# A three-layer decoder kernel: the expert layer rewritten from a loop over batches into one pipeline over pairs of tiles

### What is the reference?

```python
# x: (4, 1024, 256) f32. Three layers; the change touches only the last half of the third.
x = _layernorm(x + _L0_attn_ref(x, ...))
...
x = _layernorm(x + _L0_xattn_ref(x, ctx_768, ...))
...
x = _layernorm(x + _L0_ffn_ref(x, ...))
...
# inside _L0_ffn_ref: B, S, E = 4, 1024, 256; 8 experts; TOP_K = 2
attn_out = ctx @ out_proj_w.T + out_proj_b
x1 = _layer_norm(x + attn_out, ln1_w, ln1_b)
gates = jax.nn.softmax(x1 @ gate_w.T + gate_b, axis=-1)
_, top_idx = jax.lax.top_k(gates, TOP_K)
top_gates = jnp.take_along_axis(gates, top_idx, axis=-1)
expert_outputs = jnp.einsum('bsd,efd->bsef', x1, expert_w) + expert_b[None, None]
sel = jnp.take_along_axis(expert_outputs, top_idx[..., None], axis=2)
moe_out = jnp.sum(sel * top_gates[..., None], axis=2)
return _layer_norm(x1 + moe_out, ln2_w, ln2_b)
```

### Which lines change?

The loop is gone; 16 pairs of tiles run through one unrolled program, with activations of whole batches double buffered (`x1`, `xn` have two buffers each, and the copies out of staging tiles are gone). Work for four tiles (a "quad") is made during the quad before: transposes of its two pairs and its logits during the even pair, its gates during the odd one. The logits have the gate weights stationary and 512 token columns moving; ACT adds the gate bias on the way out, and four small transposes bring them back to token rows. The expert bias is a product of gates and biases in fp32r with three parts stacked over 24 rows; ACT copies it out and GpSimd adds it to `x1` into `acc` before the first expert adds to it. Both normalisations move from DVE to ACT as scale and shift; GpSimd takes the affine work of every pair. The experts' PSUM ring has five banks instead of six. No transposes or logits of a further batch are made behind the last one.

The diff, cut to its core (the old bodies of the other engines are left out where the new ones stand):

```diff
--- before.py
+++ after.py
@@ -1743,326 +1743,433 @@
...
+PAIRS4 = B * NT // 2
+EXPERT_RING = 5
+HALVES = NE // 2
+UNITS4 = 2 * HALVES
+W2 = 2 * P
+QUADS4, W4 = PAIRS4 // 2, 4 * P
+STACK = 3 * NE
+XT_RING = 2
+
+
...
-        x1s, xns = sb("x1s", [P, NT, C]), sb("xns", [P, NT, C])
-        out_st = keep.sem("out_st")
+        eb = sb("eb", [STACK, C], F32R)
+        gb, ln2w, ln2b = sb("gb", [NE, 1]), sb("ln2w", [P, C]), sb("ln2b", [P, C])
+        ident, nhalf, number = sb("ident", [P, P]), sb("nhalf", [P, 2]), sb("number", [P, NE])
+        x1, xn = [sb(f"x1{i}", [P, NT, C]) for i in range(2)], [sb(f"xn{i}", [P, NT, C]) for i in range(2)]
...
-            groups = [(c, k) for c in range(CHUNKS) for k in range(CT)]
-            EP = NE // 2
-
-
...
+            xT = [s.sb(f"xT{i}", [P, XT_RING, CT, W4], F32R) for i in range(2)]
+            acc, bias = s.sb("acc", [P, NT // 2, 2, C]), s.sb("bias", [P, 2, 2, C])
+            lT = s.sb("lT", [NE, W4])
+            ex, gate, kept = (s.sb(n, [P, 2, 4, NE]) for n in ("ex", "gate", "kept"))
+            idxf, top, chosen = s.sb("idxf", [P, 4, NE]), s.sb("top", [P, 4, NE]), s.sb("chosen", [P, 4, NE])
+            matches = s.sb("matches", [P, 4, 2, NE])
+            idx = s.sb("idx", [P, 4, NE], U32)
+            gsum, ginv = s.sb("gsum", [P, 4]), s.sb("ginv", [P, 4])
+            gate3 = s.sb("gate3", [P, 4, 3, NE], F32R)
+            gT = s.sb("gT", [STACK, 2, W4], F32R)
+            KINDS = ("moe", "out")
+            stats, mv, veps, rstd, shift = ({k: s.sb(f"{n}_{k}", [P, 2, 2, *tail]) for k in KINDS}
+                                            for n, tail in (("stats", (6,)), ("mv", (2,)), ("veps", ()), ("rstd", ()), ("shift", ())))
+            psE = [s.ps(f"psE{i}", [P, 2, C]) for i in range(EXPERT_RING)]
+            psX, psG, psB = s.ps("psX", [P, CT, W2]), s.ps("psG", [P, 512]), s.ps("psB", [P, 2, C])
...
-            with nc.Fori(0, B) as b:
-                with nc.Block(no_gpsimd_drain=True) as block:
-                    @block.sync
-                    def _(sp):
-
-                        sp.wait_ge(x1_kept, 1)
-                        sp.dma_start(x1s[:, :, :], x1_in[bass.ts((b + 1) % B, T), :].rearrange("(n p) c -> p n c", p=P)).then_inc(next_in, 16)
-                        sp.wait_ge(xn_kept, 1)
-                        sp.dma_start(xns[:, :, :], x_prev[bass.ts((b + 1) % B, T), :].rearrange("(n p) c -> p n c", p=P)).then_inc(next_in, 16)
-                        for tt in range(NT // 2):
-                            sp.wait_ge(fin_done, 2 * tt + 2)
-                            sp.dma_start(out[bass.ds(b * T + 2 * tt * P, 2 * P), :].rearrange("(n p) c -> p n c", p=P),
-                                         acc[:, 2 * tt:2 * tt + 2, :]).then_inc(out_st, 16)
-                        sp.wait_ge(next_in, 32)
-
-                    @block.tensor
-                    def _(pe):
-                        def expert_pair(n):
-                            t, e = tile_pair(n)
-                            if n >= 6:
-                                before, pair = tile_pair(n - 6)
-                                pe.wait_ge(e_done, scaled_sum(before, 2 * pair + 1))
-                            for k in range(CT):
-                                last = mm3(nc, psE[n % 6][:, :, :], [z[:, k, t * P:(t + 1) * P] for z in xT],
-                                           [z[:, k, 2 * e * C:(2 * e + 2) * C] for z in We], k == 0, k == CT - 1)
-                            last.then_inc(e_ps, 1)
-
-                        for n in range(NT * EP):
-                            expert_pair(n)
-                            if n == 3:
-
-                                pe.wait_ge(gate_done, 1)
-                                for t in range(NT):
-                                    last = nc.tensor.transpose(psB[t // TPC][0:NE, t % TPC * P:(t % TPC + 1) * P], gate[:, t, :], ident[:, :])
-                                last.then_inc(gT_ps, 1)
-                            if n % (2 * EP) == 5:
-
-                                if n == 5:
-                                    pe.wait_ge(gT_done, 2)
-                                for t in (n // (2 * EP) * 2, n // (2 * EP) * 2 + 1):
-                                    if t >= 2:
-                                        pe.wait_ge(b_done, t - 1)
-                                    nc.tensor.matmul(psB[t % 2][:, 0:C], gT[:, t * P:(t + 1) * P], eb[:, :], start=True, stop=True).then_inc(b_ps, 1)
-
-                        pe.wait_ge(next_in, 32)
-                        pe.wait_ge(b_done, NT)
-                        transposes_and_logits(pe, True)
-
...
+                    def transposes(i):
+                        b, _ = tile_of(i, 0)
+                        if i >= 1:
+                            pe.wait_ge(lo_done, i)
+                        if b > 0:
+                            pe.wait_ge(x_in[b % 2], loaded(b))
+                        for k in range(CT):
+                            for z in range(2):
+                                last = nc.tensor.transpose(psX[:, k, z * P:(z + 1) * P], x1[b % 2][:, tile_of(i, z)[1], k * P:(k + 1) * P], ident[:, :])
+                        last.then_inc(t_ps, 1)
+
+                    def logits(g):
+                        pe.wait_ge(lo_done, 2 * g + 2)
+                        if g >= 1:
+                            pe.wait_ge(gT_done, g)
+                        for k in range(CT):
+                            last = mm3(nc, psG[0:NE, :], [a[:, k, :] for a in Wg], [a[:, g % XT_RING, k, :] for a in xT], k == 0, k == CT - 1)
+                        last.then_inc(g_ps, 1)
+
+                    def logits_back(g):
+                        pe.wait_ge(lT_done, g + 1)
+                        for t in range(4):
+                            last = nc.tensor.transpose(psG[:, t * NE:(t + 1) * NE], lT[:, t * P:(t + 1) * P], ident[0:NE, 0:NE])
+                        last.then_inc(back_ps, 1)
+
+                    def gates_across(g):
+                        pe.wait_ge(g3_lo, g + 1)
+                        for t in range(4):
+                            last = nc.tensor.transpose(psG[0:STACK, t * P:(t + 1) * P],
+                                                       gate3[:, t, :, :].bitcast(F32).rearrange("p s e -> p (s e)"), ident[:, :])
+                        last.then_inc(gT_ps, 1)
+
+                    def biases(i):
+                        pe.wait_ge(gT_done, i // 2 + 1)
+                        if i >= 1:
+                            pe.wait_ge(b_done, i)
+                        for z in range(2):
+                            last = nc.tensor.matmul(psB[:, z, :], gT[:, i // 2 % 2, columns(i, z)], eb[:, :], start=True, stop=True)
+                        last.then_inc(b_ps, 1)
+
+                    def expert_unit(i, u):
+                        n, (half, z) = i * UNITS4 + u, divmod(u, 2)
+                        if n >= EXPERT_RING:
+                            j, v = divmod(n - EXPERT_RING, UNITS4)
+                            pe.wait_ge(e_done, summed(j, 2 * (v // 2) + 1, v % 2))
+                        for k in range(CT):
+                            last = mm3(nc, psE[n % EXPERT_RING][:, :, :], [a[:, i // 2 % XT_RING, k, columns(i, z)] for a in xT],
+                                       [a[:, k, 2 * half * C:(2 * half + 2) * C] for a in We], k == 0, k == CT - 1)
+                        last.then_inc(e_ps, 1)
+
+                    for i in range(2):
+                        transposes(i)
+                    logits(0)
+                    logits_back(0)
+                    for i in range(PAIRS4):
+                        g, odd = divmod(i, 2)
+                        ahead = g + 1 < QUADS4
+                        for u in range(UNITS4):
+                            expert_unit(i, u)
+                            if i == 0 and u == 1:
+                                gates_across(0)
+                            if i == 0 and u == 2:
+                                biases(0)
+                            if not odd and u in (0, 2) and ahead:
+                                transposes(2 * g + 2 + u // 2)
+                            if not odd and u == 3:
+                                biases(i + 1)
+                            if not odd and u == 5 and ahead:
+                                logits(g + 1)
+                            if not odd and u == 7 and ahead:
+                                logits_back(g + 1)
+                            if odd and u == 4 and ahead:
+                                gates_across(g + 1)
+                            if odd and u == 6 and ahead:
+                                biases(i + 1)
 
                 @block.scalar
                 def _(act):
+                    def high(i):
+                        act.wait_ge(t_ps, i + 1)
+                        if i >= 2 * XT_RING:
+                            act.wait_ge(e_ps, UNITS4 * (i - 2 * XT_RING + 1))
```

(248 more changed lines are left out.)

221 lines of the change are left out of this document (25 added, 196 removed).

### What does the profiler show before the change?

How to read it: one execution, slowest core, us unless ns; L and a number is a source line. 1 busy time by engine, 2 the same in 40 slices (tenths; PEclk the granted TensorE clock), 3 DMA queues, 4 the chain that set the end, 5 groups by cost and what they waited for, 6 DMA issues and landing times. The chain is left out here.

```text
span 2392.4 us, 37016 instructions
## 1 busy us (share of the span) xinstructions
PE 2100.4 (88%) x13428; PEld 1598.5 (67%) x13428; DVE 1519.5 (64%) x3321; ACT 1118.9 (47%) x1996; POOL 311.2 (13%) x410
## 2 busy tenths in 40 slices
PE   8677787999999999999936999998999998398888
PEld 7566674888888888888824454554555554277777
DVE  1666664677676776767734665765775684367777
ACT  0333332787776876867701454454554556100000
POOL 0001100000000000000011012122030020223333
PEclk9788897999999999999966899998998998688888
DMA  4111103000000000000023213122221320211110
GB/s 137 36 53 53 53 9 103 7 10 19 1 19 1 19 19 1 10 1 10 10 78 53 45 28 54 28 63 46 36 46 30 52 46 2 94 40 48 53 53 18
DMA packets 72678, 88.47 MB, mean 37 GB/s; under 512 B 15240, under 2 KB 63440, under 8 KB 72272
## 3 DMA queue, kind: packets, MB, share of 16 engines
q1 hardware_dynamic: 71392, 85.74, 14.3%
q10 hardware_dynamic: 1136, 0.73, 0.1%
HBM read 44.22 MB, written 16.78 MB: 25 GB/s over the span
## 5 line engine op out<-in xcount | busy, mean ns | idle before, releaser
L1701 DVE TENSOR_REDUCE soft_mx<-soft_bank 128x1 f32<-128x512 f32 (+3 forms) x640 | 373.5, 629 | 154.4 <-PE soft_bank L1456 116.8
L1598 ACT ACTIVATE soft_pT<-soft_psS 128x1024 f32<-128x1024 f32 (+3 forms) x384 | 303.8, 812 | 187.9 <-PE soft_psS L1488 153.4
L970 DVE TENSOR_TENSOR attn_pT<-attn_ring,attn_pT 128x512 fp32r<-128x512 f32 (+1 forms) x320 | 218.4, 683 | 134.1 <-ACT attn_pT L900 134.0
L1448 PE MATMUL soft_bank<-keep_ks,soft_qs 48*128 48x512 f32 (+3 forms) x768 | 240.5, 438 | 38.7 <-DMA keep_ks<-soft_qk 18.6
L900 ACT ACTIVATE attn_pT<-attn_ring 128x512 fp32r<-128x512 f32 (+1 forms) x320 | 194.2, 607 | 135.6 <-PE attn_ring L848 68.7
L948 DVE TENSOR_REDUCE attn_nmax<-attn_psS 128x1 f32<-128x616 f32 x256 | 203.5, 796 | 55.8 <-PE attn_psS L83 54.1
L1482 PE MATMUL soft_psS<-soft_qs,keep_ks 49*128 49x512 f32 (+3 forms) x768 | 213.2, 424 | 22.5 <-DMA soft_qs<-soft_mT 14.0
L1448 PEld LDWEIGHTS soft_bank<-keep_ks,soft_qs 48*128 48x128 f32 x768 | 111.9, 197 | 162.1 <-DVE soft_mx L1701 77.0
L890 ACT ACTIVATE attn_prob<-attn_prob,attn_rinv 128x616 f32<-128x616 f32 x256 | 203.6, 831 | 0.0
L881 ACT ACTIVATE attn_prob<-attn_psS,attn_nmax 128x616 f32<-128x616 f32 x256 | 200.2, 786 | 5.6 <-DVE attn_nmax L948 5.0
L848 PE MATMUL attn_ring<-keep_ident,attn_prob 128*128 128x128 f32 (+1 forms) x1280 | 191.2, 272 | 1.0 <-DVE attn_pT L970 0.6
(11 more groups left out here) (281 smaller groups left out, 4500.9 us busy)
## 6 DMA issues: line engine op xcount, KB each, us to landing
soft_qs<-soft_qk SPq DMA_DIRECT2D x192, 64.0 KB, 2.3
keep_ks<-soft_qk SPq DMA_DIRECT2D x192, 64.0 KB, 2.4
keep_xT<-in_xT SPq DMA_DIRECT2D x5, 1024.0 KB, 5.9
keep_xs<-in_x SPq DMA_DIRECT2D x5, 1024.0 KB, 5.2
keep_xs<-x_layer SPq DMA_DIRECT2D x5, 1024.0 KB, 6.2
keep_x1s<-x_attended SPq DMA_DIRECT2D x5, 1024.0 KB, 5.6
keep_xns<-x_layer SPq DMA_DIRECT2D x5, 1024.0 KB, 8.0
fold_x_all<-in_x SPq DMA_DIRECT2D x4, 1024.0 KB, 13.5
```

Source lines behind the costliest of these rows:

```text
L970: nc.vector.tensor_tensor(pT[1][0:rows, g % PT_RING, :], ring[at["p", u, j] % RING][0:rows, :], pT[0][0:rows, g % PT_RING, :].bitcast(F32) ...
L1448: last = nc.tensor.matmul(ps[:, i * wd:(i + 1) * wd], qs[G % RING3][rows, z, t * P:(t + 1) * P], ks[G % RING3][rows, z, c * CHUNK:c * CHUN ...
L1598: nc.scalar.activation(pT[:, (2 * u + z) % 4, :, 0:wd], psS[z][:, :, 0:wd], ACT.Exp, scale=SCALE3).then_inc(exp_done, 1)
L1701: nc.vector.tensor_reduce(heads, bank[at[name] % RING3][:, 0:len(zs) * wd].rearrange("p (z w) -> p z w", w=wd), X, ALU.max).then_inc(dve_r ...
```

### What were the times without the change?

| | us |
|---|---|
| median of 3 runs (lowest to highest) | 2402.1 (2390.95 to 2410.24) |
| the profiled execution: its time, its span | 2394.15, 2392.4 |
| PE, PEld busy in the span | 2100.4 (88%), 1598.5 (67%) |
| DVE, ACT, POOL busy in the span | 1519.5 (64%), 1118.9 (47%), 311.2 (13%) |
| stage of the experts, first weight DMA to the end | from 2069.01 |
| mean granted clock of TensorE over the span | 0.912 of 2.4 GHz |

### Faster or slower?

About level: a run takes 0.42% less time than it did.

The changed kernel takes 2387.27 us (median of 20 runs, 2377.66 to 2404.49) against 2396.07 us for the one before in the same runs (2388.48 to 2411.69): ratio 0.9958, 95% interval 0.9940 to 0.9976. That is 0.4% faster, where 1.5% was forecast: inside the range of 2330 to 2391 us, but at its upper end. The profiled execution has a span of 2386.2 us, 6.2 us less than before. Nearly all of that lies ahead of the first expert matmul, which starts at 2098.37 us instead of 2103.87; from there to the end it takes 287.8 us, before 288.5. In what follows this last stretch is called the stage.

The account below looks back on a forecast made before the run. TensorE was taken to bound the kernel: start near 2096 us, seven groups at 34.5, the last at 26 and a tail of 8 end near 2371; 2360 was taken, plus 7 for the median: 2366 us, range 2330 to 2391.

Parts of the forecast that it names:

- new wait: In each odd pair TensorE idles 5 to 6 us for the next gates, behind GpSimd's queue; clock perhaps 2 us more.
- the end behind the last expert matmul: Tail of the kernel after the last group of four tiles, put at 8 us.
- the first group: First four tiles of the expert pass, counted among seven groups at 34.5 us each.
- The choice of the centre: Span taken as 2360 us, 32 us less than 2392, although the terms end near 2371 us.
- a case with half the wait: Expert pass with half the stall of TensorE and no clock loss: end at 2340 us.
- The 7 us added for the level of the median: Added to the span of 2360 us to give the forecast of the median time.
- The start: The groups of four tiles in the expert pass begin near 2096 us.
- The last group: Last four tiles of the expert pass, put at 26 us against 34.5 for the others.
- A group without the wait: TensorE's own work for four tiles, 96 expert matmuls plus logits, transposes and biases: 27.4 us, against 36.3 before.
- Removing the boundaries: Between batches and behind the last, four boundaries of TensorE transposes, logits and loop turn go: 67 us.
- The way to 2427 us: Each stall holds TensorE's low clock 8 us more per four tiles and GpSimd slows DVE: 2427 us; slower 0.03.
- That GpSimd's operations slow DVE's: In the expert pass, part of the slow case ending at 2427 us; no size of its own given.

### Why was the prediction wrong, though its new wait was there?

The main cause of the small gain: the change takes away the three boundaries between batches, 50 us together, and gives nearly all of it back in a wait of its own making. TensorE, whose queue runs in order, stands idle in seven of the eight groups of four tiles until the gates of the next group are ready, mostly 4.5 us and 31.3 us in all, and runs at 1.2 GHz for a while behind each wait, 14.4 us more in all. That is 46 us. With all these waits moved off its path, and the same work on every engine, a group of four tiles took 26.9 us instead of 34.2 and the kernel 2339.3 us instead of 2387.3. From the first expert matmul to the end it then took 237.9 us; the kernel after takes 287.8 and the kernel before 288.5. What the change did gain, 8.8 us in the median, lies in the main ahead of that: in the profiled executions the first expert matmul comes 6.8 us sooner behind the first transposes, because four tiles and not eight are made ready for it.

What failed in the forecast are two terms of its sum, the end behind the last expert matmul and the first group, 17 us too small together, and then the step from the sum to the number given, another 11 us. The sum had the stretch from the first expert matmul to the end at 275 us, 13 less than before; it is 287.8, 0.7 less.

Point by point:

- **The end behind the last expert matmul: the largest slip in the sum, 8 us forecast, 18.2 measured.** No row stood behind the 8 us; the kernel before takes 20.3 us there (2372.08 to 2392.4). The last expert matmul starts at 2367.93, and one step runs after another: scaling, both statistics, root, shift, normalisation, six affine operations on GpSimd (2373.46 to 2377.59), statistics, root, shift, normalisation (to 2380.6). Then the last store lands at 2382.4, and SyncE clears semaphores one by one until 2385.8. The last normalisation ends 12.7 us behind the last expert matmul. That was 13.3 us in the kernel before, and 10.0 us there with the transposes, splits and logits left out. The kernel before gave the affine work of its last two tiles to DVE, which took 2.1 us for it; it now takes GpSimd 4.1 us.
- **The first group: missed by 7 us.** It was counted like the others at 34.5 us and took 41.6. Nothing has been made ahead for it: DVE had its gates at 2100.89 and then waited until 2108.63, because the bias is now added up front. The gates' transposes, a copy, the bias product, another copy and GpSimd's addition of 1.26 us must all run before the first scaling, while TensorE starts at the low clock. With the waits for gates moved away it still took 35.6 us where the later groups took 26.9.
- **The choice of the centre: 11 us.** The sum came to 2371 us, but 2360 was set as the likeliest span, a third of the way to a case with half the wait, for which no row spoke. The sum itself would have promised 21 us, of which 6.2 came. The 7 us added for the level of the median were not there: the median of the kernel after lies 1 us above its span.
- **The start, forecast at 2096 us: 2.4 us early.** The first expert matmul starts at 2098.37.
- **The last group was 3 us shorter than forecast (22.8 us for 26), and six groups at 34.2 us where 34.5 was said give 2 us.** With these the slips add up as 2.4 + 7.1 - 1.9 - 3.2 + 10.2 = 14.6 us, the whole distance from 2371.5 us to the span of 2386.2.
- **The new wait: right.** The forecast was 5 to 6 us of idle TensorE per group plus 2 us of clock, 34.5 us per group. Measured: 4.54 us in most groups, 2.1 us on average and 33.6 to 34.5 us. It named GpSimd's queue as the last link. Moving only GpSimd's work halved the wait (2.3 us) and moving only ScalarE's shortened it by 0.7 us, so GpSimd's queue was the larger part, with ScalarE's close behind it; the prediction had not seen ScalarE's. A group without the wait, forecast at 27.4 us, took 26.9.
- **Removing the boundaries, said to be worth 67 us, four times 16.7: right for three of them, wrong for the fourth.** The useless transposes and logits behind the last batch were counted as gone in full, although the predicted time itself was summed over the new stage and did not use the figure. In the kernel before they lay over the normalisations of the last tiles: with them left out the end came 6.8 us sooner after the last expert matmul, and that is their worth.
- **The way to 2427 us, a further 8 us at the low clock behind each wait, as at a batch start of the kernel before: misread.** There the matmuls kept the low clock for 4.2 to 5.6 us behind the first expert matmul of a batch, which costs half of that; behind the new waits the low clock cost 1.6 to 2.5 us. That GpSimd's operations slow DVE's was right and is part of the wait: DVE's last gate operations took some 0.6 us each in place of 0.2.

What the end looks like in the trace of the kernel after (timeline; start, us, engine, line, operation):

```profile
2367.93 0.39 PE L83 MATMUL moe_psE<-keep_We,moe_xT 128*128 128x512 f32 x1
2368.36 1.27 DVE L2137 SCALAR_TENSOR_TENSOR moe_acc<-moe_psE,moe_gate,moe_acc 128x256 f32<-128x256 f32 x3 [0.91 <-PE moe_psE L83]
...
2372.78 1.09 ACT L1989 ACTIVATE moe_acc<-moe_acc,moe_shift_moe,moe_rstd_moe 128x256 f32<-128x256 f32 x2 [7.93 <-DVE moe_shift_moe L2123]
2373.46 1.41 POOL L2031 TENSOR_TENSOR moe_acc<-moe_acc,keep_ln2w 128x256 f32<-128x256 f32 x2 [0.91 <-ACT moe_acc L1989]
...
2374.82 1.40 POOL L2034 TENSOR_TENSOR moe_acc<-moe_acc,keep_ln2b 128x256 f32<-128x256 f32 x2
2376.18 1.41 POOL L2039 TENSOR_TENSOR moe_acc<-moe_acc,keep_xn 128x256 f32<-128x256 f32 x2
2376.94 0.43 DVE L2112 BATCH_NORM_STATS2 moe_stats_out<-moe_acc 128x6 f32<-128x256 f32 x1 [4.12 <-POOL moe_acc L2039]
...
2379.49 1.09 ACT L1989 ACTIVATE moe_acc<-moe_acc,moe_shift_out,moe_rstd_out 128x256 f32<-128x256 f32 x2 [4.63 <-DVE moe_shift_out L2123]
```

The brackets name how long an engine had stood idle and what it waited for: the steps of the last tiles follow one another. And the first group, same view; DVE's idle time ahead of its first scaling, and GpSimd's addition that ends it:

```profile
2100.70 0.19 DVE L2104 TENSOR_TENSOR moe_gate<-moe_kept,moe_ginv 128x32 f32<-128x32 f32 x1
...
2107.22 1.26 POOL L2052 TENSOR_TENSOR moe_acc<-moe_bias,keep_x 128x512 f32<-128x512 f32 x1 [5.71 <-ACT moe_bias L1983]
...
2108.63 0.88 DVE L2137 SCALAR_TENSOR_TENSOR moe_acc<-moe_psE,moe_gate,moe_acc 128x256 f32<-128x256 f32 x2 [7.74 <-POOL moe_acc L2052]
```

What stays open: the first group and the end were read from the trace and not tried by themselves, and 4 us of the 50 between the kernel after and the one without waits are not accounted for by the idle time and the clock behind the seven waits.

### What carries over to other kernels?

When small work for the next round is woven into a busy engine's queue, its place must be later than the slowest chain that feeds it, counted through every queue on the way: here 1.4 us times two of distance on TensorE was worth 22 us, the order of two lines on GpSimd 19 us, and that order on GpSimd and ScalarE together 29 us, from the first expert matmul to the end. Take the sum of a pipeline as fill, first round, steady rounds, last round and drain, each from rows; here the steady rounds were forecast within 1%, and the first round and the drain were 17 us short. To judge an edit of one stage, read that stage from the trace: the layers ahead, which no edit touched, moved the whole by up to 14 us. And when such a sum is made, a hopeful case may widen the range but should not move the centre.

### What did the runs show of the hardware?

- DVE's small operations with both inputs in SBUF slow down beside a working GpSimd: the gate operations of 32 or 64 columns took 0.58 to 0.70 us in the kernel after while GpSimd did affine work, and 0.19 to 0.23 us with the affine work put behind them on GpSimd, so that it was idle at that time. The reciprocal and the reduction between them, with one input, took 0.16 to 0.18 us in both. The Trainium skill, SBUF — State Buffer, "Who interferes with whom", says that a DVE instruction with two SBUF inputs contends with a GpSimd instruction that reads SBUF, and that one with a single SBUF input, outside the two-port modes, does not; these traces agree.
- The clock. The stretch from the gates' transposes to the biases holds twelve expert matmuls and takes 3.34 us at 2.4 GHz. Behind waits of 1.2 to 1.3 us, with the orders on GpSimd and ScalarE both changed, it took 3.34 us in all six cases. Behind waits of 2.3 to 2.4 us, with GpSimd's alone, it took 3.34 us in three cases and 4.8 to 4.9 us in three. Behind waits of 3.4 to 5.2 us, in the kernel after, it took 4.9 to 5.8 us in all seven: part of it ran with matmuls 0.43 us apart, the 1.2 GHz level. With ScalarE's order alone the waits were 3.4 to 3.8 us, and it took 4.6 to 6.1 us in all seven. So 2.2 us less of waiting could shorten a group by 4.6 us (34.4 to 29.8).
